# Mixture of experts, then a stencil: one column product written by VectorE into the PSUM banks that TensorE adds to, the other added by TensorE, border rows fetched by small DMAs

## The chip, the cores and the metric

The kernel runs on one core of a Trainium2 chip. The metric is the device time of one execution in microseconds. The engines are TensorE (PE, with its weight loads as PEld), VectorE (DVE), ScalarE (ACT), GpSimd (POOL) and SyncE (SP), which only issues transfers here.

## The reference, cut to what matters

The first layer is a mixture of experts (8 experts, 2 per token) over 8 images of 256 x 256; it is not touched. Its output `f`, one 256 x 256 field per image, then goes through a stencil with `A_grid` (2 fields) and `B_grid` (3 fields):

```
def _L1_cond_ref(f, A_grid, B_grid, dt):
    Af = A_grid[None] * f[:, None]
    Bf = B_grid[None] * f[:, None]
    gradv_Af = _grad(Af[:, 0], 1) + _grad(Af[:, 1], 2)
    gradvv_Bf = _grad2(Bf[:, 0], 1) + _grad2(Bf[:, 1], 2) + _grad(_grad(Bf[:, 2], 2), 1) + _grad(_grad(Bf[:, 2], 1), 2)
    df = -gradv_Af + gradvv_Bf * 0.5
    f_new = f + df * dt[:, None, None]
    return jnp.maximum(f_new, 0.0)
```

`_grad` is a central first difference and `_grad2` a second difference, both with one-sided formulas at the two ends. Axis 1 runs over the rows of an image, axis 2 over its columns.

## The kernel before, in words

The first 306 us or so hold the mixture of experts, in which TensorE is busy nearly all the time. The stencil follows and is what the change touches.

The stencil works on four pairs of images, `g` = 0 to 3. A row index of 256 is split into two halves `q` of 128 partitions, so one tile of a pair is 128 x 1024: image `i`, half `q`, column `d`. Buffers alternate by `par = g % 2`.

For each pair the steps are these.

- The expert outputs are added into the field: for pair 0 by VectorE (`add_up`), for pair 1 by GpSimd (`plus`), for pairs 2 and 3 by accumulating DMAs that GpSimd issues (`add_y1`, `add_y2`). Before that ScalarE scales them by the gates (`gated`).
- ScalarE writes `FD` = field x dt into PSUM (banks 4 to 7), two instructions of 512 columns.
- VectorE (`products`) multiplies `FD` by grids: `U2` (tile t_b0f), `PB` (t_b2f), `PA` (t_a0f), `PP` (t_pf) and `PQ` (t_qf). It makes the ends of rows from small `edge_p` products, takes a difference along columns (`CC`, t_d1b2f), subtracts to get `U1` (t_u), and adds `PP` and `PQ`, shifted by two columns against each other, into `SM` (t_cols; `along_columns`).
- The term `GF` (t_kept) = field x (1 - dt x grid) comes from VectorE for pair 0 (`center_first`) and from GpSimd for the others (`center`); for pairs 1 and 2 GpSimd adds it into `SM` (`merge`).
- TensorE sums all of it in banks 0 to 3, two banks for a pair: a difference along rows is a matmul with a 256 x 256 matrix from the constants, in 128 x 128 blocks (`along_rows`, four matmuls of 512 columns for `U2` and four for `U1`); `SM` and `GF` enter through an identity matrix (`columns`, two matmuls each).
- ScalarE takes the ReLU out of PSUM into `OUT` (`relu_out`), and SyncE stores it.

Every engine works through its own list in order. Two places in these lists matter. On TensorE the last matmuls of pair `g` in 1 and 2 (`columns(g)`) stand behind the `U2` matmuls of pair `g + 1`. On ScalarE the loop over pairs is

```
for g in range(NPAIR):
    # waits, then FD(g): two activations into PSUM
    if g == 0:
        gated(1)
    if g < NPAIR - 1:
        keep(g + 1)
    if g < NPAIR - 2:
        gated(g + 2)
    if g >= 1:
        relu_out(g - 1)
```

so `relu_out(g - 1)` comes ahead of `FD(g + 1)`. `keep` prepares the factor of `GF`. The last pair's ReLU is in two instructions, one for each bank, at the end of the list.

Each fp32 matmul is two MATMUL rows in the trace, so that 128x512 "x8" is four matmuls.

Of the kernel before, what the change touches and what calls it, by code (L numbers as in the profile page):

```python
# [43 lines left out]
C_ALL = C_EDGE + 24  # L44
# [27 lines left out]
def constants():  # L72
# [10 lines left out]
    d1, d2 = stencil(T)  # L83
    c[:, C_D1:C_D1 + KD * T] = d1.T.reshape(KD, P, T).transpose(1, 0, 2).reshape(P, -1)
# [37 lines left out]
def moe_then_stencil(nc, x, ids, dt, exp_w1, exp_b1, exp_w2, exp_b2, a_grid, b_grid, small, consts, out):  # L122
# [4 lines left out]
    with ctx:  # L127
# [138 lines left out]
        with ExitStack() as phase:  # L266
            def own(name, shape, dt_=F32):
                return phase.enter_context(nc.sbuf_tensor(name, shape, dt_))


            Y1, Y2 = ([own(f"{n}_{g}", [P, 4 * D])[:, :] for g in range(NB // 2)] for n in ("t_y1", "t_y2"))
            F0, FV = ([own(f"{n}_0", [P, 4 * D])[:, :]] for n in ("t_f0", "t_f"))
            GG, GF, PA, PB, CC, U1, U2, PP, PQ, SM, OUT = (
                [own(f"{n}_{par}", [P, 4 * D])[:, :] for par in range(2)]
                for n in ("t_keep", "t_kept", "t_a0f", "t_b2f", "t_d1b2f",
                          "t_u1", "t_b0f", "t_pf", "t_qf", "t_cols", "t_out"))
            FD = [psum[:, 4 + 2 * par:6 + 2 * par, :].rearrange("p b n -> p (b n)") for par in range(2)]
            edge_p = own("edge_p", [P, 2, 2, 4, 2, 4])
# [53 lines left out]
        t_u1, t_s, t_gf, t_mm, t_relu = (sem(n) for n in ("t_u1", "t_s", "t_gf", "t_mm", "t_relu"))  # L332
# [4 lines left out]
        t_gf_pool, t_s_pool = sem("t_gf_pool"), sem("t_s_pool")  # L337
# [13 lines left out]
        MERGED = (1, NPAIR - 1)  # L351
# [37 lines left out]
        def _(sp):  # L389
# [76 lines left out]
            for g in range(NPAIR - 1):  # L466
# [15 lines left out]
        def _(act):  # L482
# [193 lines left out]
            for g in range(NPAIR):  # L676
                if g >= 2:
                    act.wait_ge(t_s, g - 1)
                    act.wait_ge(t_u2, g - 1)
                for i in range(2):  # L680
# [30 lines left out]
        def _(pool):  # L711
# [89 lines left out]
            def center(g):  # L801
                if g == 1:
# [4 lines left out]
                pool.wait_ge(t_u1, g)  # L807
                if g == 2:
                    pool.wait_ge(t_mm, 1)
                pool.tensor_tensor(GF[g % 2], GG[g % 2], field(g), ALU.mult).then_inc(t_gf_pool, 1)  # L810

            def merge(g):
                pool.wait_ge(t_s, g + 1)
                pool.wait_ge(t_gf_pool, g)
                pool.tensor_tensor(SM[g % 2], SM[g % 2], GF[g % 2], ALU.add).then_inc(t_s_pool, 1)

# [15 lines left out]
        def _(pe):  # L832
# [165 lines left out]
            def rows_mm(g, q, w, v, k, start=False, stop=False):  # L998
                v = v.rearrange("p (i q d) -> p q i d", i=2, q=2)
                return pe.matmul(banks[2 * (g % 2) + q].rearrange("p (i d) -> p i d", i=2), w, v[:, k, :, :],  # L1000
                                 start=start, stop=stop)

            def along_rows(g, col, u, start=False):
                for q in range(2):
                    for k in range(2):
                        at = col + T * k + P * q
                        rows_mm(g, q, cst[:, at:at + P], u[g % 2], k, start=start and k == 0)

            def columns(g):
                if MERGED[0] <= g < MERGED[1]:  # L1010
                    pe.wait_ge(t_s_pool, g)
                else:
                    pe.wait_ge(t_s, g + 1)
                for q in range(2):
                    last = rows_mm(g, q, ident, SM[g % 2], q, stop=True)
                    if g == NPAIR - 1 or q == 1:
                        last.then_inc(t_mm, 1)

            for g in range(NPAIR):
                if g >= 2:  # L1020
                    pe.wait_ge(t_relu, g - 1)
                if g in (0, NPAIR - 1):
                    pe.wait_ge(*((t_gf, 1) if g == 0 else (t_gf_pool, g)))
                    for q in range(2):
                        rows_mm(g, q, ident, GF[g % 2], q, start=True)
                pe.wait_ge(t_u2, g + 1)
                along_rows(g, C_D2, U2, start=(MERGED[0] <= g < MERGED[1]))
                if g >= 2:
                    columns(g - 1)
                pe.wait_ge(t_u1, g + 1)  # L1030
                along_rows(g, C_D1, U1)
                if g == 0:
                    columns(g)
            columns(NPAIR - 1)
# [3 lines left out]
        def _(dve):  # L1038
# [372 lines left out]
            def center_first():  # L1411
                dve.wait_ge(t_f, 1)
                dve.wait_ge(t_keep, 1)
                dve.tensor_tensor(GF[0], GG[0], field(0), ALU.mult).then_inc(t_gf, 1)  # L1414

            def products(g):
                par = g % 2
                f, a, b = FD[par], PA[par], PB[par]
                if g >= 2:
                    dve.wait_ge(t_mm, g - 1)  # L1420
                dve.wait_ge(t_fd, g + 1)
                dve.tensor_tensor(wide(U2[par]), over(B0), wide(f), ALU.mult).then_inc(t_u2, 1)  # L1422
                dve.tensor_tensor(wide(b), over(gr[:, 2, :]), wide(f), ALU.mult)
# [3 lines left out]
                link(last)  # L1427
                bv, cv = rows_of(b), rows_of(CC[par])
                dve.tensor_reduce(cv[:, :, 0:D:D - 1], edge_p[:, par, 1, :, :, :], AX_X, ALU.add)
                dve.tensor_reduce(rows_of(SM[par])[:, :, 0:D:D - 1], edge_p[:, par, 0, :, :, :], AX_X, ALU.add)  # L1430

                def first_of_rows():
                    return dve.tensor_tensor(cv[:, :, 1:D - 1], bv[:, :, 2:D], bv[:, :, 0:D - 2], ALU.subtract)

                def own_columns():
                    return dve.tensor_tensor(wide(a), over(A0), wide(f), ALU.mult)

                def rows_out():
                    dve.tensor_tensor(U1[par], CC[par], a, ALU.subtract).then_inc(t_u1, 1)

                def both_columns():
                    dve.tensor_tensor(wide(PP[par]), over(gr[:, 0, :]), wide(f), ALU.mult)
                    return dve.tensor_tensor(wide(PQ[par]), over(gr[:, 1, :]), wide(f), ALU.mult)

                if g == 0:
                    own_columns()
                    both_columns()
                    link(first_of_rows())
                    rows_out()
                else:  # L1450
                    first_of_rows()
                    link(own_columns())
                    rows_out()
                    link(both_columns())

            def along_columns(g):
                par = g % 2
                pv, qv = rows_of(PP[par]), rows_of(PQ[par])
# [30 lines left out]
```

## Time and profile before

| what | value |
|---|---|
| runs | 365.15, 365.17, 366.16 us; median 365.17 |
| profiled execution | 364.99 us, its span 363.3 us |
| mean granted TensorE clock | 0.943 of full speed |
| PE busy | 309.0 us, 85% of the span |
| DVE busy | 286.4 us, 79% |
| ACT busy | 251.7 us, 69% |
| POOL busy | 162.1 us, 45% |

The span is the time from the first to the last instruction of the core; the execution's own time is 1.7 us longer. The shares are means over a long stage that TensorE limits and a short one, the stencil, from about 311.8 us to the end. What the change is worth has to be read in that stretch alone.

### The profile page before, as it was taken

The page shows a single profiled execution, that of the slowest core. Times are in us where ns is not written, and L with a number is a line of the kernel's source. Part 1 is how long each engine was busy: PE and PEld are TensorE (multiplying, and loading weights), DVE is VectorE, ACT ScalarE, POOL GpSimd, SP SyncE. Part 2 cuts the span into 40 slices and gives each one's busy share as a digit, 9 for nine tenths or more (in the row PEclk, how much of TensorE's full clock was granted, in tenths as well). Part 3 has the DMA queues.
Part 4 walks back from the last instruction along what each step waited for, and adds up shares of the span by engine and source line. Part 5 has one row for each costly group of instructions (what it writes and reads, how often), then busy time and mean ns, then how long its engine had stood idle before and what let it go on. Part 6 is the DMA issues. An engine that isn't in the chain of part 4 may idle for free.

```text
span 363.3 us, 7106 instructions
## 1 busy us (share of the span) xinstructions
PE 309.0 (85%) x2257; PEld 281.3 (77%) x2257; DVE 286.4 (79%) x517; ACT 251.7 (69%) x462; POOL 162.1 (45%) x118
## 2 busy tenths in 40 slices
PE   1758231999999999999999999999999996099996
PEld 1647120999999999999999999999999996034342
DVE  4998884678878868878887886897888691599993
ACT  1669005697998799789789878978978861297112
POOL 1445414133545555653552565555355324076540
PEclk9999855699999999999999999999999999579999
DMA  8903408966667777765766787576574400886413
GB/s 277 372 0 91 142 9 312 375 230 217 234 228 268 274 276 250 279 236 179 274 237 218 260 289 274 197 262 230 182 275 131 141 4 29 257 251 128 114 60 116
DMA packets 49812, 74.31 MB, mean 205 GB/s; under 512 B 3325, under 2 KB 40575, under 8 KB 49664
## 3 DMA queue, kind: packets, MB, share of 16 engines
q1 hardware_dynamic: 45056, 62.13, 50.2%
q0 software_dynamic: 4368, 11.54, 10.6%
q10 hardware_dynamic: 368, 0.39, 0.3%
q8 instruction: 10, 0.16, 0.2%
q14 instruction: 10, 0.08, 0.1%
HBM read 63.56 MB, written 9.31 MB: 201 GB/s over the span
## 4 chain that ended last, share of the span: by engine, by line
PE 73%; DVE 15%; issue 5%; DMA 4%; POOL 2%; SPq 0%; ACT 0%; DVEq 0%; POOLq 0%
PE psum L974 31%; PE psum L952 26%; PE psum L1000 6%; PE psum L945 5%; PE psum L921 2%; PE psum L947 2%; DVE st L1082 1%; DVE z L1072 1%; DMA t_y<-y_rows 1%; POOL rs L724 1%; DMA x_sb<-in_x_dram 1%; DVE h_tok L1108 1%; DVE t_b0f L1422 1%; DMA gathered<-h_rows,src_cur 1%; POOL rs L728 1%
## 5 line engine op out<-in xcount | busy, mean ns | idle before, releaser
L754 POOL DMA_INDIRECT gathered<-h_rows,src_cur x40 | 76.4, 1910 | 113.4 <-DVE src_cur L1254 75.9
L974 PE MATMUL psum<-w_split,hid 128*128 128x256 f32 x936 | 117.8, 285 | 0.2 <-issue 0.2
L974 PEld LDWEIGHTS psum<-w_split,hid 128*128 128x128 f32 x936 | 113.7, 192 | 0.3 <-issue 0.3
L952 PE MATMUL psum<-slot_h,w_split 128*128 128x256 f32 x768 | 97.3, 287 | 2.0 <-DVE slot_h L1271 2.0
L952 PEld LDWEIGHTS psum<-slot_h,w_split 128*128 128x128 f32 x768 | 95.5, 196 | 2.3 <-issue 2.3
L1265 DVE TENSOR_TENSOR w_split<-raw_b,w_split 128x2048 fp32r<-128x2048 f32 x23 | 52.7, 2292 | 24.2 <-ACT w_split L568 24.2
L591 ACT ACTIVATE relu<-psum,b_cur 128x256 f32<-128x256 f32 x128 | 53.5, 484 | 13.1 <-PE psum L952 11.1
L600 ACT ACTIVATE hid<-relu 128x512 fp32r<-128x512 f32 (+1 forms) x92 | 50.6, 584 | 10.1 <-DVE relu L1277 10.1
L1259 DVE TENSOR_TENSOR w_split<-raw_a,w_split 128x2048 fp32r<-128x2048 f32 x23 | 52.5, 2282 | 6.0 <-DMA gathered<-h_rows,src_cur 5.0
L767 POOL DMA_INDIRECT y_rows<-y_sb,dst_cur x39 | 44.7, 1146 | 25.9 <-issue 11.4
L561 ACT ACTIVATE w_split<-raw_a 128x2048 fp32r<-128x2048 f32 x23 | 44.6, 1937 | 15.9 <-DMA raw_a<-in_L_cond_exp_w_dram 15.9
L1288 DVE TENSOR_TENSOR hid<-relu,hid 128x512 fp32r<-128x512 f32 x64 | 42.0, 688 | 10.3 <-ACT hid L600 9.6
L568 ACT ACTIVATE w_split<-raw_b 128x2048 fp32r<-128x2048 f32 x23 | 44.5, 1936 | 3.3 <-DMA raw_b<-in_L_cond_exp_w_dram 3.3
L945 PE MATMUL psum<-slot_h,w_split 128*128 128x256 f32 x112 | 26.3, 332 | 0.0
L947 PE MATMUL psum<-slot_h,w_split 128*128 128x128 f32 x112 | 24.9, 223 | 0.0
L588 ACT ACTIVATE relu<-psum,b_cur 128x128 f32<-128x128 f32 x56 | 17.4, 363 | 7.3 <-PE psum L947 7.3
L947 PEld LDWEIGHTS psum<-slot_h,w_split 128*128 128x128 f32 x112 | 21.5, 192 | 0.0
L945 PEld LDWEIGHTS psum<-slot_h,w_split 128*128 128x128 f32 x112 | 21.1, 189 | 0.0
L921 PE MATMUL psum<-cst,gathered 128*128 128x128 f32 x80 | 13.5, 285 | 6.3 <-DMA gathered<-h_rows,src_cur 6.3
L1271 DVE TENSOR_TENSOR slot_h<-psum,slot_h 128x512 fp32r<-128x512 f32 (+1 forms) x23 | 14.0, 610 | 5.8 <-ACT slot_h L575 5.3
L861 PE MATMUL psum<-cst,z 128*128 128x128 f32 x32 | 8.1, 410 | 10.0 <-DVE z L1072 10.0
L1000 PE MATMUL psum<-t_kept,cst 128*128 128x512 f32 x8 | 5.7, 847 | 12.0 <-DVE t_kept L1414 12.0
(169 smaller groups left out, 359.0 us busy)
## 6 DMA issues: line engine op xcount, KB each, us to landing
raw_a<-in_L_cond_exp_w_dram SPq DMA_DIRECT2D x23, 1024.0 KB, 5.9
raw_b<-in_L_cond_exp_w_dram SPq DMA_DIRECT2D x23, 1024.0 KB, 5.7
t_y<-y_rows SPq DMA_DIRECT2D x6, 512.0 KB, 8.2
x_sb<-in_x_dram SPq DMA_DIRECT2D x4, 512.0 KB, 7.0
h_rows<-h_tok SPq DMA_DIRECT2D x16, 128.0 KB, 2.2
x_sb<-t_y POOLq DMA_DIRECT2D x4, 512.0 KB, 4.7
out_dram<-t_out SPq DMA_DIRECT2D x3, 512.0 KB, 3.0
b_all<-in_L_cond_exp_b_dram SPq DMA_DIRECT2D x1, 1024.0 KB, 9.8
```

The lines of the kernel that those rows point to most:

```text
L561: act.activation(w_split[:, 0, par, 0, :], w1_raw[par], ACT.Copy).then_inc(w1_hi, 1)
L568: act.activation(w_split[:, 1, par, 0, :], w2_raw[par], ACT.Copy).then_inc(w2_hi, 1)
L591: last = act.activation(relu[:, bank, i, :], banks[bank][:, ST * i:ST * i + ST], ACT.Relu, bias=bias)
L600: act.activation(hid[:, par, 0, 2 * bank:2 * bank + 2, 0:n], relu[:, bank, :, 0:n], ACT.Relu if width(k) == 1 else ACT.Copy).then_inc(hid_ ...
L754: pool.indirect_dma_start(out=gathered[:, par, t, :], out_offset=None, in_=h_rows, in_offset=bass.IndirectOffsetOnAxis(ap=src_cur[:, par, ...
L767: pool.indirect_dma_start(out=y_rows, out_offset=bass.IndirectOffsetOnAxis(ap=dst_cur[:, par, t:t + 1], axis=0), in_=y_sb[:, par, t, :], i ...
L945: pe.matmul(both, w_split[:, 0, par, 0, at:at + P], slot_h[:, par, :, k, 0:P], start=(k == 0), stop=False)
L947: last = pe.matmul(both[:, 0, :], w_split[:, 0, par, 1, at:at + P], slot_h[:, par, 0, k, 0:P], start=False, stop=(k == KD - 1))
L952: last = pe.matmul(banks[bank][:, ST * (blk % 2):ST * (blk % 2) + rows], w_split[:, 0, par, w, at:at + P], slot_h[:, par, h, k, 0:rows], s ...
L974: last = pe.matmul(banks[bank][:, D * t:D * t + D], hid[:, par, h, blk, P * t:P * t + P], w_split[:, 1, par, w, D * blk:D * blk + D], star ...
L1259: dve.tensor_tensor(w_split[:, 0, par, 1, :], w1_raw[par], w_split[:, 0, par, 0, :].bitcast(F32), ALU.subtract).then_inc(w1_lo, 1)
L1265: dve.tensor_tensor(w_split[:, 1, par, 1, :], w2_raw[par], w_split[:, 1, par, 0, :].bitcast(F32), ALU.subtract).then_inc(w2_lo, 1)
```

## The change

In pairs 0 to 2 VectorE writes one column product straight into the two PSUM banks where TensorE accumulates (`total`, the view `SUM`), and clears the end columns there by a memset; the other product `PP`, with the ends of the rows in it, is added by TensorE through the identity (`added(g, PP)`). So `along_columns` is gone for these pairs. For the last pair the two products are still made apart, and VectorE adds them into the banks. `GF` of every pair comes from GpSimd and enters through the identity; `center_first` on VectorE and `merge` on GpSimd are gone. Ahead of the stencil four matmuls with `start=True` (`t_open`) write into the banks.

The matrices for differences along rows are applied in their diagonal blocks alone for pairs 0 to 2 (`own_rows`, two matmuls instead of four). What a half needs from its neighbour is one border row each of `U2` and `U1`. Four DMAs for each pair copy these rows into a tile `NEXT`, and two matmuls (`next_rows`) add them, in the list behind the next pair's `U2`. The last pair uses all four blocks (`all_rows`), with its `U1` split by image into two pieces.

The diff at its core:

```
+            def rows_next(g):
+                par = g % 2
+                if g >= 2:
+                    sp.wait_ge(t_mm, g - 1)
+                else:
+                    sp.wait_ge(next_clear, par + 1)
+                for n, (u, ready) in enumerate(((U2, t_u2), (U1, t_u1))):
+                    sp.wait_ge(ready, g + 1)
+                    for q, row in ((0, 0), (1, P - 1)):
+                        sp.dma_start(NEXT[par][2 * q + n:2 * q + n + 1, :].rearrange("p (i d) -> p i d", i=2),
+                                     u[par][row:row + 1, :].rearrange("p (i q d) -> p i q d", i=2, q=KD)[:, :, 1 - q, :]
+                                     ).then_inc(next_in[par], 16)
+
+            rows_next(0)
+            for g in range(LAST):
+                if g + 1 < LAST:
+                    rows_next(g + 1)
                 sp.wait_ge(t_relu, g + 1)
                 sp.dma_start(out_tok[:, 4 * g:4 * g + 4, :],
...
                 if g >= 2:
-                    act.wait_ge(t_s, g - 1)
-                    act.wait_ge(t_u2, g - 1)
+                    act.wait_ge(t_u1, g - 1)
...
+            center(0)
             plus(1, 0)
             plus(1, 1)
...
-            merge(1)
-            pool.wait_ge(t_s_pool, 1)
             center(3)
-            merge(2)
...
+            pe.wait_ge(grid_in, 64)
+            pe.wait_ge(y_first[0][0], 16)
+            for par in range(2):
+                for q in range(2):
+                    last = pe.matmul(banks[2 * par + q], ident, cst[:, C_D1:C_D1 + KD * T], start=True, stop=False,
+                                     skip_group_check=True)
+                last.then_inc(t_open, 1)
...
+            def next_rows(g):
+                pe.wait_ge(next_in[g % 2], 64 * (g // 2 + 1))
+                for q in range(2):
+                    last = pe.matmul(banks[2 * (g % 2) + q], cst[:, C_NEXT + P * q:C_NEXT + P * q + P],
+                                     NEXT[g % 2][:, :], start=False, stop=False, skip_group_check=True)
+                last.then_inc(t_mm, 1)
...
+            for g in range(NPAIR):
+                pe.wait_ge(t_seed, g + 1)
+                if g < LAST:
                     pe.wait_ge(t_s, g + 1)
+                    added(g, PP)
                 pe.wait_ge(t_u2, g + 1)
+                (own_rows if g < LAST else all_rows)(g, C_D2, U2)
+                if g >= 1:
+                    next_rows(g - 1)
+                pe.wait_ge(t_gf_pool, g + 1)
+                added(g, GF)
+                if g < LAST:
+                    pe.wait_ge(t_u1, g + 1)
+                    own_rows(g, C_D1, U1)
+            for i in range(2):
+                pe.wait_ge(t_u1, NPAIR + i)
+                all_rows(LAST, C_D1, U1, i)
...
                 if g >= 2:
                     dve.wait_ge(t_mm, g - 1)
+                    dve.wait_ge(t_relu, g - 1)
```

VectorE's list for pair 2, buffers of parity 0, before:

```order
L1422 TENSOR_TENSOR t_b0f_0<-grid,psum 128x1024 [waits t_fd,t_mm]
L1423 TENSOR_TENSOR t_b2f_0<-gr,psum 128x1024
L1425 TENSOR_TENSOR edge_p<-psum,edge_w 128x32 x2
L1429 TENSOR_REDUCE t_d1b2f_0<-edge_p 128x4x2 [waits chain]
L1430 TENSOR_REDUCE t_cols_0<-edge_p 128x4x2
L1433 TENSOR_TENSOR t_d1b2f_0<-t_b2f_0 128x4x254
L1436 TENSOR_TENSOR t_a0f_0<-grid,psum 128x1024
L1439 TENSOR_TENSOR t_u1_0<-t_d1b2f_0,t_a0f_0 128x1024 [waits chain]
L1442 TENSOR_TENSOR t_pf_0<-gr,psum 128x1024
L1443 TENSOR_TENSOR t_qf_0<-gr,psum 128x1024
L1459 TENSOR_TENSOR t_cols_0<-t_pf_0,t_qf_0 128x4x254 [waits chain]
```

And VectorE's list for the same pair in the changed kernel:

```order
L1474 MEMSET psum 128x4x2 [waits t_relu,t_mm]
L1478 TENSOR_TENSOR psum<-gr,psum 128x2x2x254 [waits t_fd]
L1484 TENSOR_TENSOR edge_p<-psum,edge_w 128x32 x2
L1487 TENSOR_TENSOR t_pf_0<-gr,psum 128x4x254
L1489 TENSOR_REDUCE t_pf_0<-edge_p 128x4x2 [waits chain]
L1495 TENSOR_TENSOR t_b0f_0<-grid,psum 128x1024
L1497 TENSOR_REDUCE t_d1b2f_0<-edge_p 128x4x2
L1498 TENSOR_TENSOR t_b2f_0<-gr,psum 128x1024
L1499 TENSOR_TENSOR t_a0f_0<-grid,psum 128x1024
L1501 TENSOR_TENSOR t_d1b2f_0<-t_b2f_0 128x4x254 [waits chain]
L1503 TENSOR_TENSOR t_u1_0<-t_d1b2f_0,t_a0f_0 128x1024 [waits chain]
```

Eight wide operations have become seven; the column products have moved to the front of the list, `U2` from the first wide place to the third, and `U1` to the end.

TensorE's list for pair 2 before; t_cols_1 is what ends pair 1:

```order
L1000 MATMUL psum<-t_b0f_0,cst 128x512 [waits t_u2,t_relu]
L1000 MATMUL psum<-t_b0f_0,cst 128x512 x3
L1000 MATMUL psum<-t_cols_1,cst 128x512 [waits t_s_pool]
L1000 MATMUL psum<-t_cols_1,cst 128x512
L1000 MATMUL psum<-t_u1_0,cst 128x512 [waits t_u1]
L1000 MATMUL psum<-t_u1_0,cst 128x512 x3
```

And TensorE's list for pair 2 in the changed kernel, where t_next_1 is what ends pair 1:

```order
L1032 MATMUL psum<-t_pf_0,cst 128x512 [waits t_s,t_seed]
L1032 MATMUL psum<-t_pf_0,cst 128x512
L1032 MATMUL psum<-t_b0f_0,cst 128x512 [waits t_u2]
L1032 MATMUL psum<-t_b0f_0,cst 128x512
L1050 MATMUL psum<-t_next_1,cst 128x512 [waits next_in1]
L1050 MATMUL psum<-t_next_1,cst 128x512
L1032 MATMUL psum<-t_kept_0,cst 128x512 [waits t_gf_pool]
L1032 MATMUL psum<-t_kept_0,cst 128x512
L1032 MATMUL psum<-t_u1_0,cst 128x512 [waits t_u1]
L1032 MATMUL psum<-t_u1_0,cst 128x512
```

Six matmuls stand between the start of a pair's list and the end of the pair before, as they did, but the first two now wait for `PP` and its ends (`t_s`), no longer for `U2`.

TensorE's list for the last pair, before:

```order
L1000 MATMUL psum<-t_kept_1,cst 128x512 [waits t_gf_pool,t_relu]
L1000 MATMUL psum<-t_kept_1,cst 128x512
L1000 MATMUL psum<-t_b0f_1,cst 128x512 [waits t_u2]
L1000 MATMUL psum<-t_b0f_1,cst 128x512 x3
L1000 MATMUL psum<-t_cols_0,cst 128x512 [waits t_s_pool]
L1000 MATMUL psum<-t_cols_0,cst 128x512
L1000 MATMUL psum<-t_u1_1,cst 128x512 [waits t_u1]
L1000 MATMUL psum<-t_u1_1,cst 128x512 x3
L1000 MATMUL psum<-t_cols_1,cst 128x512 [waits t_s]
L1000 MATMUL psum<-t_cols_1,cst 128x512
```

And TensorE's list for the last pair in the changed kernel:

```order
L1032 MATMUL psum<-t_b0f_1,cst 128x512 [waits t_u2,t_seed]
L1032 MATMUL psum<-t_b0f_1,cst 128x512 x3
L1050 MATMUL psum<-t_next_0,cst 128x512 [waits next_in0]
L1050 MATMUL psum<-t_next_0,cst 128x512
L1032 MATMUL psum<-t_kept_1,cst 128x512 [waits t_gf_pool]
L1032 MATMUL psum<-t_kept_1,cst 128x512
L1031 MATMUL psum<-t_u1_1,cst 128x256 [waits t_u1]
L1031 MATMUL psum<-t_u1_1,cst 128x256 x3
L1031 MATMUL psum<-t_u1_1,cst 128x256 [waits t_u1]
L1031 MATMUL psum<-t_u1_1,cst 128x256 x3
```

Two matmuls fewer stand here, and `GF` has moved from ahead of `U2` to behind it. All that is left now waits for `U2`, which itself comes later in VectorE's list: behind both column products and their sum.

## Rows read from the trace of the kernel before

**Rows 1.** Busy time per pair (PE, PEld, DVE, ACT, POOL), then granted clock and DMA.

```profile
337.40:347.55 10.15, 9.72 (x23) 3.92 (x22) 10.05 (x13) 2.22 (x3) 5.51 (x3) 1.00 0.43 106
347.55:357.44 9.89, 9.89 (x24) 4.37 (x23) 9.79 (x13) 1.02 (x1) 2.35 (x1) 1.00 0.10 35
357.44:363.30 5.86, 2.35 (x6) 0.76 (x4) 0.00 (x0) 1.19 (x2) 0.00 (x0) 0.99 0.38 132
```

**Rows 2.** The chain that ended last, in order of time: start, us, what.

```profile
327.11 1.13 DVE t_b0f L1422
...
329.38 0.21 DVE edge_p L1425 x2
...
329.61 0.19 DVE t_d1b2f L1429
...
332.18 1.23 DVE t_u L1439
...
337.40 1.22 DVE t_b0f L1422
...
338.75 21.05 PE psum L1000 x48
```

**Rows 3.** Timeline of ScalarE from 316 us on.

```profile
316.21 0.69 ACT L689 ACTIVATE psum<-t_f,dt_b 128x512 f32<-128x512 f32 x1 [1.84 <-DVE t_f L1393]
...
321.44 3.29 ACT L672 ACTIVATE t_y<-t_y,gates 128x256 f32<-128x256 f32 x8
324.63 1.28 ACT L689 ACTIVATE psum<-x_sb,dt_b 128x512 f32<-128x512 f32 x2
...
344.18 1.03 ACT L646 ACTIVATE t_out<-psum 128x1024 f32<-128x1024 f32 x1 [7.36 <-PE psum L1000]
345.10 1.30 ACT L689 ACTIVATE psum<-x_sb,dt_b 128x512 f32<-128x512 f32 x2
...
359.83 0.60 ACT L705 ACTIVATE t_out<-psum 128x512 f32<-128x512 f32 x1 [0.26 <-PE psum L1000]
```

**Rows 4.** Timeline of TensorE at full clock.

```profile
31.36 2.17 PE L872 MATMUL psum<-eye_rw,hT 128*128 128x136 f32 x16 [1.01 <-ACT hT L524]
...
331.29 3.60 PE L1000 MATMUL psum<-t_b0f,cst 128*128 128x512 f32 x8
334.73 3.60 PE L1000 MATMUL psum<-t_u,cst 128*128 128x512 f32 x8
```

**Rows 5.** Timelines of GpSimd and VectorE in the stencil.

```profile
311.84 0.88 DVE L1393 SCALAR_TENSOR_TENSOR t_f<-t_y,gates,x_sb 128x256 f32<-128x256 f32 x2 [5.92 <-DMA t_y<-y_rows]
...
318.61 4.87 POOL L790 TENSOR_TENSOR x_sb<-x_sb,t_y 128x1024 f32<-128x1024 f32 x2 [10.93 <-ACT t_y L672]
...
335.70 1.77 DVE L1459 TENSOR_TENSOR t_cols<-t_pf,t_qf 128x1016 f32<-128x1016 f32 x1
```

**Rows 6.** Transfers: issues, KB each, median us to landing.

```profile
x_sb<-t_y POOLq DMA_DIRECT2D x4, 512.0 KB, 4.7
...
out_dram<-t_out SPq DMA_DIRECT2D x2, 256.0 KB, 2.2
```

**Rows 7.** Timeline of TensorE, three starts after an idle stretch.

```profile
24.06 2.15 PE L872 MATMUL psum<-eye_rw,hT 128*128 128x136 f32 x8 [2.46 <-ACT hT L524]
...
42.02 0.23 PE L897 MATMUL psum<-m_bf,before_bf 128*128 128x136 bf16 x1 [4.80 <-DVE m_bf L1163]
...
317.49 3.78 PE L1000 MATMUL psum<-t_kept,cst 128*128 128x512 f32 x4 [12.03 <-DVE t_kept L1414]
```

**Rows 8.** Short stretches, columns as in the first group: third from the end, granted clock.

```profile
23.50:24.00 0.50, 0.00 (x0) 0.00 (x0) 0.50 (x2) 0.50 (x2) 0.00 (x0) 1.00 0.00 0
42.20:42.40 0.20, 0.20 (x7) 0.20 (x5) 0.06 (x1) 0.10 (x1) 0.00 (x0) 0.77 0.35 105
308.40:308.60 0.20, 0.00 (x0) 0.00 (x0) 0.00 (x0) 0.00 (x0) 0.00 (x0) 0.87 0.03 0
...
322.20:322.40 0.20, 0.20 (x1) 0.05 (x1) 0.20 (x2) 0.20 (x2) 0.20 (x1) 1.00 1.05 338
```

More of the change, by code:

```diff
@@ L83, in constants @@
     d1, d2 = stencil(T)
+    for q in range(KD):
+        row, other = (P - 1, P) if q == 0 else (P, P - 1)
+        for n, m in enumerate((0.5 * d2, d1)):
+            c[2 * q + n, C_NEXT + P * q + row % P] = m[row, other]
     c[:, C_D1:C_D1 + KD * T] = d1.T.reshape(KD, P, T).transpose(1, 0, 2).reshape(P, -1)
@@ L1034, in _ @@
-            columns(NPAIR - 1)
+                        last = rows_mm(g, q, cst[:, at:at + P], u[g % 2], k, i)
+                    if i == 1:
+                        last.then_inc(t_mm, 1)
+            def next_rows(g):
+                pe.wait_ge(next_in[g % 2], 64 * (g // 2 + 1))
+                for q in range(2):
+                    last = pe.matmul(banks[2 * (g % 2) + q], cst[:, C_NEXT + P * q:C_NEXT + P * q + P],
+                                     NEXT[g % 2][:, :], start=False, stop=False, skip_group_check=True)
+                last.then_inc(t_mm, 1)
@@ L1418, in products @@
                 f, a, b = FD[par], PA[par], PB[par]
+                fv, total = images(f), SUM[par]
+                ends = psum[:, 2 * par:2 * par + 2, :].rearrange("p q (i d) -> p (q i) d", i=2)[:, :, 0:D:D - 1]
                 if g >= 2:
                     dve.wait_ge(t_mm, g - 1)
-                dve.wait_ge(t_fd, g + 1)
-                dve.tensor_tensor(wide(U2[par]), over(B0), wide(f), ALU.mult).then_inc(t_u2, 1)
-                dve.tensor_tensor(wide(b), over(gr[:, 2, :]), wide(f), ALU.mult)
+                    dve.wait_ge(t_relu, g - 1)
+                else:
+                    dve.wait_ge(t_open, par + 1)
+                if g == LAST:
+                    dve.wait_ge(t_fd, 2 * g + 2)
+                    dve.wait_ge(ends_clear, 1)
+                    dve.tensor_tensor(images(PQ)[:, :, :, 1:D - 1], across(1)[:, :, :, 0:D - 2], fv[:, :, :, 0:D - 2],
+                                      ALU.mult)
+                else:
+                    dve.memset(ends, 0.0)
+                    for i in range(2):
+                        at = slice(i, i + 1) if g == 0 else slice(0, 2)
+                        dve.wait_ge(t_fd, i + 1 if g == 0 else 2 * g + 2)
+                        last = dve.tensor_tensor(total[:, at, :, 1:D - 1], across(1)[:, at, :, 0:D - 2],
+                                                 fv[:, at, :, 0:D - 2], ALU.mult)
+                        if g > 0:
+                            break
+                    last.then_inc(t_seed, 1)
                 for kind in range(2):
@@ L1435, in own_columns @@
[L1435 to L1454, printed above, removed]
@@ L1456, in along_columns @@
[L1456 to L1460 removed]
+                chained(dve.tensor_tensor(wide(b), over(gr[:, 2, :]), wide(f), ALU.mult))
+                dve.tensor_tensor(wide(a), over(A0), wide(f), ALU.mult)
+                dve.wait_ge(chain, steps[0])
+                link(dve.tensor_tensor(cv[:, :, 1:D - 1], bv[:, :, 2:D], bv[:, :, 0:D - 2], ALU.subtract))
```

123 lines of the change are left out of this document (57 added, 66 removed).

## The prediction

> **What bounds the kernel now.** I read the chain that ended last first. From 327 to 339 us it runs through VectorE, one operation behind the other: the start of `U2` of pair 1 is at 327.11, that of pair 2 at 337.40, 10.3 us apart, and a wide operation takes 1.13 us of it [rows 2]. After that the chain changes over to TensorE, 48 rows without a break to the last ReLU, 21.05 us [rows 2]. The busy times per pair say why both fit: in pair 2 VectorE is busy 10.05 of 10.15 us and TensorE 9.72, in pair 3 they are busy 9.79 and 9.89 of 9.89 [rows 1]. So both engines are full, and taking work from one of them gains only what the other allows, and only if no wait between them gets longer. That is why I then followed the third party, ScalarE. Its ReLU of pair 1 stands idle 7.36 us for TensorE and starts at 344.18; behind it in the list `FD` of pair 3 starts at 345.10 and ends at 346.40, 1.15 us ahead of the 347.55 at which VectorE starts that pair [rows 1, 3]. This 1.15 us is the slack of a loop that closes over three engines: VectorE's products, TensorE's matmuls, ReLU, `FD`, VectorE's next products.
>
> **Prices.** TensorE: four 512-column matmuls start at 331.29 and the next four at 334.73, so 0.86 us each at the full clock [rows 4]. From VectorE's `U2` (337.40 + 1.22) to the first matmul at 338.75 is 0.13 us [rows 2]; from there six matmuls and the hand-over take 5.43 us until the ReLU at 344.18, that is 6 x 0.86 + 0.27 [rows 2, 3]. ReLU to `FD` is 0.92 us, `FD` 1.30 [rows 3]. I take 0.1 us for other hand-overs, an estimate near those 0.13. VectorE: 1.13 for a wide operation (1.22 if its end counts), 0.21 for the two edge products, 0.19 for a small reduction to its end and 0.1 to the next start, an estimate from 0.21 for two small operations [rows 2].
>
> **VectorE's own work.** Pair 0 loses `GF` and the sum `SM`, pairs 1 and 2 lose `SM` each: four wide operations, 4 x 1.13 = 4.5 us. Pair 3 has eight as before. A new pair is 7 x 1.13 + 0.21 + 2 x 0.1 + 0.1 for the chained difference, 8.4 us; the memset of the ends waits for the ReLU alone and runs while `FD` is still being written, so it costs nothing. If VectorE alone set the pace, all 4.5 us would be saved. I do not think it does.
>
> **Start of pair 1.** ScalarE's list up to `FD` of pair 1 is the same and was packed: the gates end right at the 324.63 where that `FD` starts; it ends at 325.91 [rows 3]. What it also needs is GpSimd's two sums of pair 1 (4.87 us, 2.4 each, from 318.61 to 323.48 [rows 5]). `GF` of pair 0 now goes ahead of them on GpSimd: it starts when the field is done, at the 316.2 at which ScalarE's second `FD` piece starts [rows 3], and takes 2.4, so it ends at 318.6 where the sums began anyway. Cost 0 with a cover of 1.1 us. VectorE is done with pair 0 at about 316.9 (end of `FD`, 316.21 + 0.69) + 8.1 = 325.0, so pair 1 waits for `FD` and starts at 326.0. That is 1.1 us earlier than 327.11.
>
> **The loop per pair.** For pairs 1 and 2 from the end of `FD`: 0.1 to VectorE; column product 1.13, edges 0.21, `PP` 1.13, its ends 0.19, together 2.66; 0.1 to TensorE; `PP` (2 matmuls), `U2` (2) and the previous pair's border rows (2) and the hand-over 5.43; ReLU 0.92; `FD` 1.30. Sum 10.5 us. The six matmuls are as many as before, but they start when `PP` is ready, 2.8 us into the pair, where they started 1.35 into it (338.75 - 337.40); the loop is closed 1.4 us later and its slack of 1.15 is used up. VectorE's 8.4 us are done 2 us earlier and it waits. So `FD` of pair 3 ends at 325.91 + 2 x 10.5 = 346.9, and pair 3 starts at 347.0 instead of 347.55. Of 4.5 us of removed work 0.5 has arrived.
>
> **The last pair.** VectorE: 1.13 + 0.21 + 1.13 + 0.19 for products and ends, 1.13 for their sum, 1.22 for `U2`: 5.0, so `U2` ends at 352.0 and TensorE starts at 352.15. Everything TensorE has left stands behind this: four matmuls for `U2`, two for border rows, two for `GF`, 8 x 0.86 = 6.9; then 16 rows of 256 columns. The trace has 136 columns at (2.17 - 0.28) / 15 = 0.126 us a row, taking 0.28 as one row's own length, and 512 at 0.43 [rows 4]; on the line between these 256 take 0.22, so 3.6. VectorE has `U1` ready some 5 us after `U2`, well inside the 6.9. With 0.27 the last ReLU starts at 352.15 + 6.9 + 3.6 + 0.3 = 362.9. Before, it was 359.83 [rows 3]: pair 3 started with `U2`, so that TensorE could begin 1.35 us in. I leave what follows as it was, 3.5 us to 363.3 [rows 1, 3]. The end moves by +3.1 us. Against the profiled 364.99 that is 368.1; the median of the runs is 0.2 higher, so **368.2 us**.
>
> **Edits that cost nothing.** The four opening matmuls start when VectorE gets its first expert rows at 311.84 [rows 5]; even at half clock (four rows in 3.78 us [rows 7], so 1.8 a matmul) the first two end at 315.5, ahead of pair 0, and all at about 319, when `PP` of pair 0 is ready. The border-row DMAs of pair 0 go out at 325.0 and are needed when TensorE has done `PP` and `U2` of pair 1, at 328.7 + 3.4 = 332.1; landings here have medians of 2.2 and 4.7 us [rows 6], so 2 us of cover remain even by the longer one, for which no more than an issue or two is to be taken off; pairs 1 and 2 have more, since VectorE now ends each 2 us early. On SyncE the store of pair 0 stands behind the border rows of pair 1, which are issued at 334.6, before the ReLU that the store needs is done. GpSimd's sums for `GF` fall away and nobody waits for GpSimd. Not shown by the trace is a VectorE operation that writes PSUM. At the lower end it costs no more than others (ones that read PSUM take 1.22, one without PSUM 1.23 [rows 2]); at the upper end I use the slowest operation of this size, 1.77 [rows 5], 0.55 more, three times on the path, +1.7. I take nothing, since it is nearest to its own kind.
>
> **Rivals.** *TensorE's clock falls ahead of the last pair.* TensorE ends `U1` of pair 2 at 347.7 and then idles 4.4 us to 352.15. In this trace an idle stretch of 2.46 us left the clock at 2.4 GHz; in one of 4.80 it was still there at the end and halved 0.3 us into the work; in the one of 12.03 it halved 3.1 us after the last matmul [rows 7, 8]. 4.4 us lies between. Coming back took from 317.49 to 322.2, 4.7 us of work at 1.2 GHz [rows 7, 8], which gives away half of that, 2.3 us: 370.5, and with 1.3 to 2.9 for a shorter or longer return 369.5 to 371.1. The Trainium skill, "TensorE: Matmul & The Clock Gate", section "HAM oscillation — how this bites in real kernels", warns of just this, that waits between bursts of matmuls put the array back to its lower clock burst after burst. By that rule the last pair starts at the lower clock; the 2.46 us stretch here did not do it and the longer ones did, so I don't carry it over to the 2 us gaps between the other pairs.
>
> *VectorE sets the pace after all*, the case on the other side. If the loop were shorter than VectorE's 8.4 us, pairs 1 and 2 would take 2 x 2.1 us less: 368.2 - 4.2 = 364.0, faster by 0.3%. It decides where six matmuls and the ReLU wait take 3.3 us instead of 5.43, which at 0.86 each they cannot, unless ScalarE's `FD` went ahead of the ReLU, which its list does not allow. For it speaks only that VectorE is busy 10.05 of 10.15 us.
>
> *Border rows land late.* From pair 0's margin of 7 us on, each us is a us: 369.2 at 1 us. Behind the queue of six 512 KB loads this could happen once. Against it: those loads are needed by ScalarE at 324 us and have landed.
>
> **How the numbers follow.** Forecast 368.2 with 0.51, its own range 367.0 to 369.3; clock 0.31; late rows 0.05; these three are slower, 0.87. VectorE's pace has 0.09, half of it on either side of its 364.0; none of these 0.04, for the most part a loss under 1 us. The range of 8 in 10 takes in the clock case and a PSUM write at its upper end: 366.6 to 371.0. About 0.3% (1.1 us) is what a measurement can tell from no change; faster than 364.1 gets 0.05, between 0.08, slower 0.87.
>
> **What would show it.** In the changed profile: VectorE idle about 2 us ahead of pairs 2 and 3 for `FD`; ScalarE's ReLU of pair 0 followed directly by `FD` of pair 2, pair 1 by pair 3; starts of pairs at 326.0, 336.5, 347.0; TensorE idle over 4 us and then 32 rows without a break to the last two ReLUs at 362 and 363. I am wrong if VectorE has no idle time, if `FD` waits for an accumulating DMA, if TensorE waits for the border rows, or if VectorE's product into PSUM takes much over 1.2 us.

## The result and the profile after

The changed kernel takes 370.34 us (median of four runs, 369.66 to 372.98), the kernel before 365.23 beside it (365.15 to 366.16): ratio 1.0148, 95% interval 1.0123 to 1.0174. It is slower by 1.5%, inside the predicted range of 366.6 to 371.0 and 2.1 us above the 368.2. The profiled execution took 369.66 us with a span of 367.8.

The chain that ended last, in the stencil (start, us, what):

```profile
324.77 1.20 ACT psum L712 x2
326.00 1.22 DVE psum L1478
327.41 1.12 DVE t_pf L1487
328.77 3.67 PE psum L1032 x8
332.44 1.73 PE psum L1050 x4
334.22 0.90 issue
335.12 1.30 ACT psum L712 x2
336.45 1.22 DVE psum L1478
...
345.57 1.30 ACT psum L712 x2
347.06 1.21 DVE t_qf L1471
...
350.95 1.13 DVE t_b0f L1495
352.22 5.37 PE psum L1032 x8
357.59 1.72 PE psum L1050 x4
359.31 1.72 PE psum L1032 x4
361.03 3.47 PE psum L1031 x16
```

Before, VectorE alone and then TensorE alone made this chain [rows 2]. Now each pair goes once around three engines: `FD` from ScalarE, VectorE's column products, TensorE's `PP`, `U2` and the previous pair's border rows, and back to ScalarE. The "issue" of 0.90 us is the ReLU that stands in ScalarE's list between the border rows and `FD`:

```profile
334.20 1.02 ACT L672 ACTIVATE t_out<-psum 128x1024 f32<-128x1024 f32 x1 [3.60 <-PE psum L1050]
335.12 1.29 ACT L712 ACTIVATE psum<-x_sb,dt_b 128x512 f32<-128x512 f32 x2
...
344.65 1.02 ACT L672 ACTIVATE t_out<-psum 128x1024 f32<-128x1024 f32 x1 [6.80 <-PE psum L1050]
345.57 1.29 ACT L712 ACTIVATE psum<-x_sb,dt_b 128x512 f32<-128x512 f32 x2
...
364.52 0.60 ACT L727 ACTIVATE t_out<-psum 128x512 f32<-128x512 f32 x1 [0.27 <-PE psum L1031]
```

In these rows of ScalarE's timeline, which answer to [rows 3], the ReLU of pair 1 starts no earlier than before (344.65, before 344.18), although VectorE has one wide operation less to do. VectorE's timeline shows who now waits:

```profile
322.48 2.12 DVE L1501 TENSOR_TENSOR t_d1b2f<-t_b2f 128x1016 f32<-128x1016 f32 x1
324.63 1.23 DVE L1503 TENSOR_TENSOR t_u<-t_d1b2f,t_a0f 128x1024 f32<-128x1024 f32 x1
...
335.37 0.07 DVE L1474 MEMSET psum<- 128x8 f32 x1 [0.87 <-ACT t_out L672]
336.45 1.22 DVE L1478 TENSOR_TENSOR psum<-gr,psum 128x1016 f32<-128x1016 f32 x1 [1.02 <-ACT psum L712]
...
347.06 1.21 DVE L1471 TENSOR_TENSOR t_qf<-gr,psum 128x1016 f32<-128x1016 f32 x1 [2.12 <-ACT psum L712]
```

Busy time per pair, columns as in [rows 1]:

```profile
326.00:336.45 10.45, 9.57 (x22) 4.12 (x23) 8.53 (x13) 6.86 (x14) 5.87 (x4) 1.00 0.71 133
336.45:347.06 10.61, 8.98 (x22) 3.76 (x21) 8.46 (x11) 3.61 (x5) 3.32 (x3) 1.00 0.41 100
347.06:367.80 20.74, 13.24 (x35) 6.72 (x33) 9.76 (x13) 2.22 (x3) 0.47 (x1) 0.89 0.22 77
```

No engine fills a pair any more: in pair 2 VectorE is busy 8.46 us of 10.61 and TensorE 8.98. And from pair 3 on TensorE has only 13.24 us of work in 20.74, at a granted clock of 0.89. Its timeline says where:

```profile
346.16 1.88 PE L1032 MATMUL psum<-t_u,cst 128*128 128x512 f32 x4
352.22 5.37 PE L1032 MATMUL psum<-t_b0f,cst 128*128 128x512 f32 x8 [4.18 <-DVE t_b0f L1495]
357.43 1.88 PE L1050 MATMUL psum<-t_next,cst 128*128 128x512 f32 x4
359.15 1.88 PE L1032 MATMUL psum<-t_kept,cst 128*128 128x512 f32 x4
360.86 3.62 PE L1031 MATMUL psum<-t_u,cst 128*128 128x256 f32 x16
```

It waits 4.18 us for `U2`, and then four matmuls that take 3.60 elsewhere [rows 4] take 5.37. Stretches of 1 us show the clock (third from the end) around them:

```profile
352.00:353.00 1.00, 0.78 (x2) 0.49 (x3) 1.00 (x3) 0.00 (x0) 0.00 (x0) 1.00 0.00 0
353.00:354.00 1.00, 1.00 (x3) 0.32 (x2) 1.00 (x2) 0.00 (x0) 0.00 (x0) 0.60 0.06 16
354.00:355.00 1.00, 1.00 (x3) 0.48 (x2) 1.00 (x2) 0.00 (x0) 0.00 (x0) 0.50 0.00 0
...
356.00:357.00 1.00, 1.00 (x3) 0.24 (x2) 0.89 (x2) 0.00 (x0) 0.00 (x0) 0.70 0.00 0
357.00:358.00 1.00, 1.00 (x4) 0.52 (x3) 0.00 (x0) 0.00 (x0) 0.00 (x0) 1.00 0.00 0
```

The clock is still at 2.4 GHz when the work resumes, falls to 1.2 about 1 us into it, and is back at about 356.6.

### The profile page after: what moved, and what is told of

The parts are those of the page before. It is cut to its first block, busy times and chain, and to the rows that moved or that the text cites. A ratio compares the mean times of both kernels' runs of the same rounds, so it can differ in the third digit from the quotient of the medians.

```text
span 367.8 us, 7142 instructions
## 1 busy us (share of the span) xinstructions
PE 310.6 (84%) x2265; PEld 282.8 (77%) x2265; DVE 281.9 (77%) x518; ACT 251.3 (68%) x462; POOL 158.7 (43%) x120
## 3 DMA queue, kind: packets, MB, share of 16 engines
q0 software_dynamic: 4368, 11.54, 10.3%
## 4 chain that ended last, share of the span: by engine, by line
PE 72%; DVE 12%; issue 5%; DMA 5%; ACT 4%; POOL 2%; SPq 0%; DVEq 0%; POOLq 0%; ACTq 0%
PE psum L995 31%; PE psum L973 26%; PE psum L966 5%; PE psum L1032 4%; PE psum L942 2%; DMA x_sb<-in_x_dram 2%; PE psum L968 2%; ACT t_y L696 2%; DVE st L1122 1%; PE psum L1050 1%; ACT psum L712 1%; DVE z L1112 1%; DMA t_y<-y_rows 1%; DVE h_tok L1148 1%; POOL rs L746 1%
## 5 line engine op out<-in xcount | busy, mean ns | idle before, releaser
L789 POOL DMA_INDIRECT y_rows<-y_sb,dst_cur x39 | 43.5, 1114 | 27.1 <-issue 11.4
L1328 DVE TENSOR_TENSOR hid<-relu,hid 128x512 fp32r<-128x512 f32 x64 | 42.0, 688 | 10.3 <-ACT hid L626 9.5
L672 ACT ACTIVATE t_out<-psum 128x1024 f32<-128x1024 f32 x3 | 3.1, 1023 | 22.9 <-PE psum L1050 22.9
```

The lines of the kernel that those rows point to most:

```text
L789: pool.indirect_dma_start(out=y_rows, out_offset=bass.IndirectOffsetOnAxis(ap=dst_cur[:, par, t:t + 1], axis=0), in_=y_sb[:, par, t, :], i ...
```

## The experiments

**Dead matmuls ahead of the last pair.** Four matmuls on constants write into a bank that holds nothing that is still needed.

```diff
+                if g == LAST:
+                    for _ in range(4):
+                        pe.matmul(banks[4], ident, cst[:, C_D1:C_D1 + KD * T], start=True, stop=True, ...)
                 pe.wait_ge(t_seed, g + 1)
```

> The changed kernel with four more matmuls of 512 columns on TensorE, behind pair 2's U1 and ahead of the last pair, into a PSUM bank that nobody reads any more; they add nothing to the result and fall into the 4.2 us in which TensorE waits. Theory A (TensorE's clock falls in that wait and the last pair begins at 1.2 GHz): the wait shrinks to under 1 us, the clock stays at 2.4 GHz to the end, and the last pair is 1.7 us shorter or more: about 368.5 us, the changed kernel's 370.3 less 1.8, and the spread of its executions (369.7 to 373.0) shrinks under 1 us. Theory B (the last pair is slow only because more matmuls stand behind U2): no change, 370.3 us, same spread.

Measured: 369.0 us, ratio to before 1.0099 (1.0077 to 1.0121), 1.3 us less than the changed kernel. TensorE's timeline:

```profile
348.50 3.60 PE L1061 MATMUL psum<-cst 128*128 128x512 f32 x8
352.85 3.67 PE L1032 MATMUL psum<-t_b0f,cst 128*128 128x512 f32 x8 [0.75 <-DVE t_b0f L1499]
```

More work made the kernel faster: the idle stretch is 0.75 us, `U2` takes 3.67 again, and the granted clock stays at 1.00 to the end. So here the clock falls because of the idle stretch, and the fall costs 1.3 us of the median (5.37 - 3.67 = 1.7 in the profiled executions). I had expected 368.5 us and a spread under 1 us; the six executions lie between 368.42 and 370.22.

**The new constants loaded last.** At the start of the changed kernel VectorE's third statistics operation waits 0.68 us for its rows and starts at 9.19, before at 8.68; 256 more constant columns are loaded ahead of it.

```diff
-            load(cst[:, C_FRONT:C_ALL], consts[:, C_FRONT:C_ALL], grid_in)
+            load(cst[:, C_FRONT:C_NEXT], consts[:, C_FRONT:C_NEXT], grid_in)
...
+            load(cst[:, C_NEXT:C_ALL], consts[:, C_NEXT:C_ALL], grid_in)
```

> The changed kernel with the 128 KB of new constants (the border-row matrices) taken out of the early load and loaded last of the front's loads. Theory A (the longer early load takes transfer time from the images, and VectorE's statistics wait 0.5 us for them): VectorE's third group of statistics starts at 8.7 us instead of 9.2, everything behind is 0.45 us earlier, 369.9 us. Theory B (the 0.5 us is chance in the transfers): the third group starts at either time and the median stays at 370.3.

Measured: 371.5 us, ratio 1.0148 (1.0121 to 1.0176); the operation starts at 9.15 after 0.65 us of waiting. So the place of the new columns in the order of the loads is not the cause. The other way round, **256 zero columns added to the kernel before**:

```diff
-C_ALL = C_EDGE + 24
+C_NEXT = C_EDGE + 24
+C_ALL = C_NEXT + KD * P
```

> The kernel before with nothing changed but 256 more columns of constants (zeros), loaded with the others: 128 KB more in the early load, and longer rows in DRAM. Theory A (the wider constants delay the images, whatever part of them is loaded late): VectorE's third group of statistics starts at 9.2 us instead of 8.7, and the time rises by 0.4 us to 365.6. Theory B (the 0.5 us belongs to something else in the changed program): 8.7 us and 365.2.

Measured: 365.7 us, ratio 1.0007 (0.9994 to 1.0021), the operation at 8.99 after 0.49. Inconclusive: 0.3 of the 0.5 us comes with the columns, by one trace each, and the total can't be told from no change. What of such a shift reaches the end is taken up in the last point on the prediction.

**Border rows first.** In pairs 1 to 3 the two matmuls that end the pair before stand ahead of the pair's own work.

```diff
             for g in range(NPAIR):
+                if g >= 1:
+                    next_rows(g - 1)
                 pe.wait_ge(t_seed, g + 1)
...
-                if g >= 1:
-                    next_rows(g - 1)
```

> The changed kernel with the two matmuls on the border rows of pair g moved ahead of all matmuls of pair g+1 (in all three places). Theory A (the loop of PP, U2, border rows, ReLU, FD sets the pace of pairs 1 and 2, and the last pair's end is TensorE's backlog behind U2): the ReLU no longer waits for the next pair's products, VectorE's 8.5 us set the pace, pair 3 starts at about 343.5 us instead of 347.1, 2 matmuls less stand behind its U2: 363.5 us, faster than the kernel before (365.2). Theory B (the border rows' transfers land late, so that TensorE now waits for them at the head of every pair): pairs stay 10.5 us apart and only the last two matmuls are gained, 368.6 us.

Measured: 365.19 us, ratio 0.9994 (0.9977 to 1.0010), as fast as the kernel before. The loop is gone: the ReLU of pair 0 starts at 331.27, without a wait, not at 334.20. But 1.7 us of what I had expected (363.5) did not come. ScalarE's timeline:

```profile
331.27 1.01 ACT L672 ACTIVATE t_out<-psum 128x1024 f32<-128x1024 f32 x1
...
339.98 1.02 ACT L672 ACTIVATE t_out<-psum 128x1024 f32<-128x1024 f32 x1 [3.04 <-PE psum L1050]
344.30 1.30 ACT L712 ACTIVATE psum<-x_sb,dt_b 128x512 f32<-128x512 f32 x2 [3.29 <-DMA x_sb<-t_y]
```

The ReLU no longer holds `FD` of pair 3; now the accumulating DMA that makes the field of pair 3 does, and pair 3 starts at 345.80 instead of the 343.5 I had worked out. I had not asked what stands next behind the wait that I removed.

**All four blocks, no border rows.** The differences along rows as before, everything else as in the change.

```diff
-                (own_rows if g < LAST else all_rows)(g, C_D2, U2)
-                if g >= 1:
-                    next_rows(g - 1)
+                all_rows(g, C_D2, U2)
...
-                    own_rows(g, C_D1, U1)
+                    all_rows(g, C_D1, U1, done=True)
```

> The changed kernel with the border rows undone: all four 128x128 blocks for U2 and for U1 in every pair, as before the change, no border-row transfers and no matmuls on them; a pair is then complete on TensorE behind its own U1. Theory A (the wait of the ReLU for matmuls behind the next pair's products is what costs): the ReLU of a pair comes behind its own U1, TensorE has 12 matmuls a pair, 10.3 us, and never idles between pairs; the last relu starts at 359 us, 364.6 us, no slower than the kernel before. Theory B (the column products moved to the front of VectorE's list cost, whatever the rows do): it stays slower than before by 2 us or more, 367.5 us or above.

Measured: 365.23 us, ratio 0.9996 (0.9976 to 1.0016). TensorE is busy for 33.00 us of the 33 from 327 to 360:

```profile
327.00:360.00 33.00, 33.00 (x85) 15.87 (x84) 26.86 (x38) 12.39 (x21) 9.69 (x6) 1.00 0.45 106
```

With twelve matmuls a pair, 10.3 us, TensorE sets the pace as it did before, and behind it the new order of VectorE's products loses nothing. So the column products at the front do not cost by themselves; together with the run before, in which only the border-row matmuls moved, the loss comes from where those stand.

**`FD` ahead of the ReLU in ScalarE's list.**

```diff
-                if g >= 1:
-                    relu_out(g - 1)
+                if g >= 2:
+                    relu_out(g - 2)
...
+            relu_out(LAST - 1)
```

(The first stands behind `FD`, ahead of `keep`.)

> The changed kernel with ScalarE's list alone altered: FD of pair g comes ahead of the ReLU of pair g-2 instead of behind it. Theory A (the loop PP, U2, border rows, ReLU, FD sets the pace): FD is off the loop, VectorE waits for the ReLU alone; pair 2 starts when pair 0's ReLU is done, only 0.5 us earlier since the accumulating DMA for pair 2 lands at about 334, pair 3 about 1.6 us earlier in all (345.5 instead of 347.1): about 368.3 us, less if TensorE's wait ahead of the last pair gets so short that its clock stays up. Theory B (VectorE waits for FD because the field is late): no change, 370.3 us.

Measured: 368.3 us, ratio 1.0074 (1.0049 to 1.0098), as expected. `FD` of pair 2 comes at 334.11, now after the DMA, but VectorE's start of pair 2 then waits 1.32 us for the ReLU, because its memset and product write the banks which that ReLU reads:

```profile
336.49 1.22 DVE L1479 TENSOR_TENSOR psum<-gr,psum 128x1016 f32<-128x1016 f32 x1 [1.32 <-ACT t_out L672]
```

The loop is cut in one place and holds in another. The end is of the same kind: TensorE idles 2.88 us and `U2` takes 5.37, so the clock falls there too.

**Border rows first, and the last accumulating DMA issued earlier.** The border rows as above, and on GpSimd:

```diff
             add_y1(3)
-            center(2)
             add_y2(3)
+            center(2)
             center(3)
```

> The kernel with the border-row matmuls first in every pair, and on GpSimd the second accumulating DMA of pair 3 issued ahead of GF of pair 2 instead of behind it. Theory A (what kept that kernel at 365.2 instead of 363.5 is this transfer, which is issued behind GF of pair 2 and so landed only at 344.3, with VectorE idle for 1.8 us): the DMA is issued 3 us or more earlier, FD of pair 3 waits for nobody, pair 3 starts at about 344.2 instead of 345.8: 363.6 us. Theory B (transfers are slow there whenever they are issued): 365.2 us.

Measured: 366.1 us, ratio 1.0021 (1.0004 to 1.0038); theory B. GpSimd's timeline:

```profile
337.74 0.86 POOL L821 DMA_DIRECT2D x_sb<-t_y  x1 [6.01 <-DMA x_sb<-t_y]
```

The second transfer waits 6.01 us for the first into the same field, so it goes out at 337.74, as without the swap (337.81). The 0.9 us above the run without the swap fit the clock of the two profiled executions: it fell ahead of the last pair here (idle 2.54 us, `U2` 5.37) and stayed there (2.44, 3.67). No run tests this.

**The same with `GF` ahead of `U2` in the last pair**, first with the swap on GpSimd, then without:

```diff
+                if g == LAST:
+                    pe.wait_ge(t_gf_pool, g + 1)
+                    added(g, GF)
                 pe.wait_ge(t_u2, g + 1)
                 (own_rows if g < LAST else all_rows)(g, C_D2, U2)
-                pe.wait_ge(t_gf_pool, g + 1)
-                added(g, GF)
+                if g < LAST:
+                    pe.wait_ge(t_gf_pool, g + 1)
+                    added(g, GF)
```

> As the kernel with border rows first and the DMA issued early, and in the last pair alone GF's two matmuls stand ahead of U2's four instead of behind. Theory A (the end is TensorE's backlog behind the last U2): two matmuls, 1.7 us, leave the backlog as far as the column products are ready before U2 (1.2 us): 362.3 us. Theory B (the end is set by U1 of the last pair): no gain over the kernel without it, 363.6 us.

> The run e7_best without its GpSimd part: the border rows first in pairs 1 to 3 and GF ahead of U2 in the last pair; both accumulating DMAs and GF are issued in the order of the changed kernel. Theory A, the order of the issues on GpSimd is worth nothing, since the second accumulating DMA waits for the first in either order: the same time as e7_best, 363.5 us, ratio to the kernel before 0.995, within 0.3%. Theory B, the swap was what made e7_best faster: 364.5 us or more, ratio 0.998 or above.

Measured: 363.5 us, ratio 0.9954 (0.9938 to 0.9969), and 363.6, ratio 0.9950 (0.9931 to 0.9968). Both beat the kernel before as well as the changed one; the swap is worth nothing. For the first I had expected 362.3, a gain of 1.3 on a base of 363.6; the base came out at 366.1 and the gain is 2.6. Part of it is the clock, which fell in the base's profiled execution and stays up here. The chain of the second, in order of time:

```profile
337.64 6.22 DMA x_sb<-t_y
...
348.11 1.25 DVE psum L1498
349.39 5.42 PE psum L1032 x12
354.81 3.65 PE psum L1031 x16
```

The next bound is that DMA, 6.22 us, ahead of the last pair. TensorE's wait there is 0.96 us and its clock stays up.

**The last pair alone.** The loop of pairs 1 and 2 stays; in the last pair the border rows and `GF` stand ahead of `U2`, at first both behind the wait for VectorE's sum (`t_seed`).

```diff
                 pe.wait_ge(t_seed, g + 1)
+                if g == LAST:
+                    next_rows(g - 1)
+                    pe.wait_ge(t_gf_pool, g + 1)
+                    added(g, GF)
                 ...
                 (own_rows if g < LAST else all_rows)(g, C_D2, U2)
-                if g >= 1:
+                if 1 <= g < LAST:
                     next_rows(g - 1)
```

(`GF` behind `U2` then for `g < LAST` alone.)

> The changed kernel with one edit: in the last pair alone the border rows of pair 2 and GF stand ahead of U2 on TensorE; the loop of the pairs before is left as it is. Theory A, what was lost at the end is work that stood behind U2 with nothing to do ahead of it: the last pair still starts at 347.0 and U2 is ready at 352.2, but TensorE has four matmuls, 3.4 us, ahead of it, so its idle stretch there falls from 4.2 to under 1 us, the clock stays at 2.4 GHz, and after U2 stand 3.6 + 3.6 us instead of 12.3: last ReLU near 359.7, span 363.0, 364.8 us, ratio to the kernel before 0.999. Theory B, the loop of pairs 1 and 2 is the loss, and the end only follows from it: no more than the 1.3 us of the run with dead matmuls comes back, 369.0 us or more.

Measured: 368.5 us, ratio 1.0076 (1.0046 to 1.0107), 3.7 us above what I expected. TensorE's timeline:

```profile
351.45 2.66 PE L1050 MATMUL psum<-t_next,cst 128*128 128x512 f32 x4 [2.97 <-DVE psum L1499]
353.91 2.94 PE L1032 MATMUL psum<-t_kept,cst 128*128 128x512 f32 x4
```

I had overlooked the wait for the sum, which stands ahead of all. TensorE idles 2.97 us for it, the clock falls, and the four matmuls take 5.2 us in place of 3.4. With the border rows ahead of that wait, where they need nothing of the last pair:

```diff
+                if g == LAST:
+                    next_rows(g - 1)
                 pe.wait_ge(t_seed, g + 1)
                 if g == LAST:
-                    next_rows(g - 1)
                     pe.wait_ge(t_gf_pool, g + 1)
```

> The run e10_last_only with the border rows of pair 2 ahead of the wait for VectorE's sum in the last pair, where they need nothing of that pair; GF stays behind that wait and ahead of U2. The loop of pairs 1 and 2 is the changed kernel's. Theory A, the last pair's order and the clock make most of the loss: TensorE ends pair 2 at about 347.9, the border rows take it to 349.6, the sum is there at 351.3, so the idle stretch is 1.7 us and the clock stays; GF to 353.1, U2 to 356.6, U1 to 360.1, last ReLU 360.3 instead of 364.5: 366.1 us, ratio to the kernel before 1.002; the 2.4 us up to the run e9_next_gf are the loop's. Theory B, the clock falls here too, or the loop is most of the loss: 367.5 us or more.

Measured: 366.13 us, ratio 1.0022 (1.0008 to 1.0037), as expected. The profiled execution, 367.13 us, is the slowest of the twelve.

```profile
349.75 1.88 PE L1050 MATMUL psum<-t_next,cst 128*128 128x512 f32 x4
352.89 1.98 PE L1032 MATMUL psum<-t_kept,cst 128*128 128x512 f32 x4 [1.25 <-DVE psum L1500]
354.71 3.60 PE L1032 MATMUL psum<-t_b0f,cst 128*128 128x512 f32 x8
```

Here the clock stays up ahead of the last pair. So the medians make a ladder: 370.3 for the change; 366.1 with two pieces of work moved ahead of `U2` in the last pair, which also keeps the clock (-4.2, of which the clock is 1.3 by the first run); 363.6 with the loop opened as well (-2.5).

## Why the prediction was right in kind and 2 us short

- **Both engines are full, and the loop over three engines decides.** Right. The starts were given as 326.0, 336.5 and 347.0 and measured 326.00, 336.45 and 347.06; the waits for `FD` are there, and the ReLU is followed directly by `FD`. The run with border rows first opened the loop and pair 2 then started 0.20 us after VectorE was ready (335.53).
- **The last pair.** Right up to the start of its matmuls: 352.15 given, 352.22 measured, idle 4.4 given and 4.18 measured. The 256-column rows took 3.62 (16 rows), as worked out.
- **TensorE's clock: the step that failed.** I took the fall ahead of the last pair as a rival with 0.31 and left it out of the sum; it happened. `U2` took 5.37 where the sum had 3.4 to 3.6, and the last ReLU started at 364.52 instead of 362.9, 1.6 later. With it the rival's 370.5 stands 0.2 from the median, which is in part luck: at the measured 1.7 it would have been 369.9, and the other 0.5 us stays open (last point below). Its price was mis-sized the other way: 2.3 given, 1.7 in the rows, since the clock came back after about 3.4 us at 1.2 GHz (353.2 to 356.6), where I had taken 4.7 from [rows 7, 8]. The row of 4.80 idle in that group was nearer to 4.4 than the one of 2.46, and it had fallen; I should have followed the nearer row. The Trainium skill, "TensorE: Matmul & The Clock Gate", section "HAM oscillation — how this bites in real kernels", had warned that waits between bursts put the array back to its lower clock. The trace agrees for this gap of 4.18 us, except that the burst did not start at the lower clock but fell to it about 1 us in; the gaps of 0.88 and 1.63 us ahead of pairs 1 and 2 left the clock alone.
- **VectorE's pace and late border rows.** Neither occurred. TensorE never waited for a border row in the changed kernel; with border rows first it waited 0.49 us once.
- **A product into PSUM.** 1.22 us, the lower end; the 1.77 that I had kept as upper end has another cause (last section).
- **VectorE ready with pair 0 at 325.0.** Wrong by 0.9 us: L1501 took 2.12 us and it was done at 325.86. That was hidden only by the 0.1 us that were left to `FD`.
- **What the sum did not have:** a later and less steady start of the stencil. `FD` of pair 1 starts at 324.63 and 324.56 in the two traces of the old program, and between 324.67 and 326.35 in the eleven of the changed kernel and its variants; the waits ahead of it are for the loads `t_y<-y_rows`. The changed kernel's own trace is the earliest of the eleven and the shortest of its four executions, which spread over 3.3 us, 0.7 below their median where I had allowed 0.2. So it is in part luck that pair 1 starts just at 326.00, and the 0.5 us that the clock leaves unexplained may be this start. No run isolates it.

## What to carry to other kernels

When an operation is moved to the front of one engine's list, follow what it pushes back around the whole loop of engines, and price the loop rather than the work removed. At the end of a pipeline, put matmuls that need nothing new ahead of the one that is waited for: they fill the stretch, keep the clock and shorten what stands behind. When a wait is taken away, look first at what arrives next; here the accumulating DMA took back 2.3 of the 3.6 us by which pair 3 was to start earlier.

## What the runs showed of the hardware

**The clock after short idle stretches.** Ahead of the last pair TensorE's clock fell 0.4 to 1.3 us after the work resumed behind idle stretches of 4.19 us (constants last), 4.18 (the change), 2.97 (last pair alone), 2.88 (`FD` first) and 2.54 (border rows first with the swap), each time for 1.7 to 1.8 us of loss; behind 2.44 (border rows first) and 1.25 (border rows ahead of the sum) it stayed. In pair 0 such lengths went either way. Four rows each from the constants last, the border rows first with the swap, and the border rows ahead of the sum:

```profile
327.59 3.61 PE L1033 MATMUL psum<-t_u,cst 128*128 128x512 f32 x4 [2.46 <-DVE t_u L1504]
...
320.46 1.96 PE L1032 MATMUL psum<-t_pf,cst 128*128 128x512 f32 x4 [2.91 <-DVE t_pf L1489]
...
320.79 3.75 PE L1032 MATMUL psum<-t_pf,cst 128*128 128x512 f32 x4 [2.93 <-DVE t_pf L1495]
```

The 1.96 are at 2.4 GHz, the 3.61 and 3.75 at 1.2; in these two the clock had fallen shortly before the work resumed (granted 0.74 from 327 to 328, and 0.50 from 320 to 321). So for stretches from 2.44 to 2.97 us these traces, one execution each, do not say whether the clock falls, and the 2.46 us of [rows 7] was no safe ground even for another 2.46.

**VectorE's operations with both operands in SBUF end 1.08 us after GpSimd's.** L1501 subtracts two pieces of a tile in SBUF. In the changed kernel it starts at 322.48, while GpSimd's sums run:

```profile
318.65 4.87 POOL L812 TENSOR_TENSOR x_sb<-x_sb,t_y 128x1024 f32<-128x1024 f32 x2
```

These end at 323.52, and L1501 at 324.60, 1.08 us later: it took 2.12 instead of 1.21. In the run with the constants loaded last it starts at 323.00 and takes 3.28; GpSimd's sums end at 325.20, it at 326.28, again 1.08 later. The 1.77 of the kernel before [rows 5] is the same: GpSimd's `GF` (334.04, 2.35 us) ended at 336.39, the sum at 337.47. There it also went the other way round: GpSimd's `GF` that starts at 326.17, while VectorE's sum of two SBUF tiles runs to 327.11, took 3.17 us instead of 2.35. The Trainium skill, "SBUF — State Buffer", section "SBUF: two separate sides", states that a VectorE operation with two SBUF inputs and a GpSimd operation that reads SBUF exclude each other for the whole of one; the trace agrees three times to 0.01 us. VectorE's products that read one operand from PSUM kept their 1.21 beside the same sums. No run here takes GpSimd's sums away, so this is read from coincidence in time, not shown by an experiment.
